# One pass of reciprocal square roots for the two normalisations of neighbouring groups

## The diff under test

The x statistics of group g+1 stop at the variance. Behind the statistics of group g's sum VectorE finishes what is left of them, waits until the x normalisation of group g+1's predecessor has read its scales, and computes both reciprocal square roots in one pass over 14 columns, followed by one shift for both. ScalarE's two normalisations wait for this one signal. The first group's x scales and the last group's z scales are still computed alone.

```diff
--- before.py
+++ after.py
@@ -77,6 +77,7 @@
 BIAS_FIRST = 3
 PER_ROUND = 28
 X_STEPS = 26
+X_STATS = 15
 STATS_STEPS = 26
 ROUTE_STEPS = 16
 PLACE_STEPS = 10
@@ -317,7 +318,7 @@
         stats_step = sem("stats_step")
         x_step = sem("x_step")
         x_scale_ready = sem("x_scale_ready")
-        z_scale_ready = sem("z_scale_ready")
+        scales_ready = sem("scales_ready")
         xn_ready = sem("xn_ready")
         xT_mm = sem("xT_mm")
         xT_ready = sem("xT_ready")
@@ -850,9 +851,12 @@
             def over_experts(a):
                 return a.unsqueeze(2).to_broadcast([P, G, E])
 
-            def rsqrt(t, a):
-
-                u, w, r = var_u[:, a, :], rs_a[:, a, :], rs[:, a, :]
+            def side(a, which):
+                return a[:, 1, :] if which == "x" else a[:, 0, :] if which == "z" else a[:, :, :].rearrange("p a s -> p (a s)")
+
+            def rsqrt(t, which):
+
+                u, w, r = side(var_u, which), side(rs_a, which), side(rs, which)
                 t.wait()
                 t.did(v.tensor_scalar(w.bitcast(I32), u.bitcast(I32), 1, None, ALU.arith_shift_right))
                 yield
@@ -870,13 +874,13 @@
                     t.did(v.scalar_tensor_tensor(out=r, in0=w, scalar=1.5, in1=r, op0=ALU.add, op1=ALU.mult))
                     yield
 
-            def shifts(a, ready):
-
-                v.scalar_tensor_tensor(out=shift[:, a, :], in0=mv[:, a, :, 0], scalar=-1.0, in1=rs[:, a, :], op0=ALU.mult, op1=ALU.mult).then_inc(ready, 1)
-
-            def x_scales(g, b, loads=1, first=False):
-
-                t = Steps(dve, x_step, X_STEPS * g)
+            def shifts(lo, hi, ready):
+
+                v.scalar_tensor_tensor(out=shift[:, lo:hi, :], in0=mv[:, lo:hi, :, 0], scalar=-1.0, in1=rs[:, lo:hi, :], op0=ALU.mult, op1=ALU.mult).then_inc(ready, 1)
+
+            def x_stats(g, b, loads=1):
+
+                t = Steps(dve, x_step, X_STEPS + X_STATS * (g - 1) if g > 0 else 0)
                 for s in range(G):
                     for h, (lo, hi) in enumerate(PARTS):
                         if s == lo:
@@ -890,13 +894,14 @@
                 t.wait()
                 t.did(v.tensor_scalar(var_u[:, 1, :], mv[:, 1, :, 1], 1.0, EPS, ALU.mult, ALU.add))
                 yield
-                if not first:
-                    dve.wait_ge(xn_ready, G * g)
-                for _ in rsqrt(t, 1):
-                    yield
-                t.wait()
-                shifts(1, x_scale_ready)
-                assert t.n == X_STEPS, t.n
+                if g == 0:
+                    for _ in rsqrt(t, "x"):
+                        yield
+                    t.wait()
+                    shifts(1, 2, x_scale_ready)
+                    assert t.n == X_STEPS, t.n
+                else:
+                    assert t.n == X_STATS, t.n
 
             def over_columns(a):
                 return a.unsqueeze(2).to_broadcast([P, PICK, P])
@@ -997,7 +1002,7 @@
                     t.did(v.copy_predicated(table[:, :, :], newer[:, :, :], psum[:, 4:4 + KD, 0:D]))
                 return t.n
 
-            first_round = edge_before + pick_round(0, edge_before, x_scales(0, 0, first=True))
+            first_round = edge_before + pick_round(0, edge_before, x_stats(0, 0))
             dve.wait_ge(n_max_ready, 1)
             most = dve.value_load(n_max[0:1, 0:1], min_val=0, max_val=ECT)
             with dve.If(most > PICK):
@@ -1111,7 +1116,7 @@
             def group(g, b, first=False, last=False, loads=1):
 
                 t = Steps(dve, stats_step, STATS_STEPS * g)
-                scales = iter(()) if last else x_scales(g + 1, 1 - b, loads)
+                scales = iter(()) if last else x_stats(g + 1, 1 - b, loads)
                 router = iter(()) if first else route(g - 1, (g - 1) % RZ)
                 places = iter(()) if g < 2 else place(g - 2, (g - 2) % RZ)
 
@@ -1159,13 +1164,15 @@
                 t.did(v.tensor_scalar(var_u[:, 0, :], mv[:, 0, :, 1], 1.0 + EPS, EPS * EPS, ALU.mult, ALU.add))
                 fill(scales)
                 fill(router)
-                for _ in rsqrt(t, 0):
-                    fill(scales)
+                for _ in scales:
+                    pass
+                if not last:
+                    dve.wait_ge(x_step, X_STEPS + X_STATS * (g + 1))
+                    dve.wait_ge(xn_ready, G * (g + 1))
+                for _ in rsqrt(t, "z" if last else "both"):
                     fill(router)
                 t.wait()
-                shifts(0, z_scale_ready)
-                for _ in scales:
-                    pass
+                shifts(0, 1 if last else 2, scales_ready)
                 for _ in router:
                     pass
                 assert t.n == STATS_STEPS, t.n
@@ -1378,7 +1385,7 @@
                     for q in range(3):
                         x_copy(g, q)
                 elif x_side:
-                    act.wait_ge(x_scale_ready, g + 1)
+                    act.wait_ge(scales_ready, g)
                     for s in range(3):
                         x_norm(g, s, b)
                     x_copy(g, 0)
@@ -1391,7 +1398,7 @@
                 if older:
                     exp_gap(g - 2)
                 if z_side:
-                    act.wait_ge(z_scale_ready, g)
+                    act.wait_ge(scales_ready, g)
                     wait_from(act, sent[(g - 1) % RZ], 16 * 2 * G * ((g - 1) // RZ))
                     for s in range(4):
                         z_norm(g - 1, s, (g - 1) % RZ)
```

## The program it belongs to

```python
def _layernorm(x, axis=-1, eps=1e-05):
    m = jnp.mean(x, axis=axis, keepdims=True)
    v = jnp.var(x, axis=axis, keepdims=True)
    return (x - m) / jnp.sqrt(v + eps)
...
x = x + gnn(_layernorm(x), edge_weight, src, dst)      # X @ W, W is 256x256, built from the edges that fall in it
x = x + ffn(_layernorm(x)[None], gamma, beta, Wr, br, W1, b1, W2, b2)[0]
...
def ffn(x, ...):                                       # E = 8 experts, K = 2 of them per row, D = 256, H = 512
    xn = (x - mu) * rsqrt(var + EPS) * gamma + beta
    logits = xn @ Wr + br
    top_vals, top_idx = top_k(logits, K)
    w = softmax(top_vals)
    y = sum over the two chosen e of w_e * (gelu(xn @ W1[e] + b1[e]) @ W2[e] + b2[e])
```

## Where the time went without the edit

| what | value |
|---|---|
| time, median of 3 runs | 1032.91 us (1032.13 to 1033.24) |
| profiled execution, its span | 1030.5 us |
| TensorE matmul busy | 902.1 us (88%) |
| VectorE busy | 738.3 us (72%), 2300 instructions |
| ScalarE busy | 635.6 us (62%) |
| GpSimd busy | 608.7 us (59%) |
| scatter to the slots (L572) | 196 instructions, 197.6 us |
| expert stage | from about 363 us to the end |

### Profiler output for the unedited kernel

The page is one execution under the profiler, slowest core; times in us unless marked ns, Lnnn a source line. Parts: engine busy times, 40 slices in busy tenths (PEclk is TensorE's granted clock), DMA queues, the critical chain, the costliest instruction groups (busy, mean ns, idle before and its releaser), DMA issues. The chain is left out here.

```text
span 1030.5 us, 25462 instructions
## 1 busy us (share of the span) xinstructions
PE 902.1 (88%) x6852; PEld 864.3 (84%) x6853; DVE 738.3 (72%) x2300; ACT 635.6 (62%) x1325; POOL 608.7 (59%) x463
## 2 busy tenths in 40 slices
PE   4658898989874189999999999999999999999991
PEld 3547777777763189999999999999999999999991
DVE  6767999999856257777777777777777777777760
ACT  2726666666651157667766677667776677766760
POOL 4131777777777614585656565656655655656553
PEclk9689898989875589999999999999999999999996
DMA  6034767777654644565545554555545554555542
GB/s 184 1 108 106 244 214 235 216 238 220 200 191 160 199 112 74 83 107 83 87 82 90 91 85 78 87 86 93 87 82 82 94 91 77 87 84 96 87 62 31
DMA packets 96200, 121.46 MB, mean 118 GB/s; under 512 B 15240, under 2 KB 73776, under 8 KB 96028
## 3 DMA queue, kind: packets, MB, share of 16 engines
q0 software_dynamic: 39904, 53.56, 30.5%
q1 hardware_dynamic: 55944, 66.55, 22.8%
q10 hardware_dynamic: 308, 0.85, 0.3%
HBM read 51.93 MB, written 68.98 MB: 117 GB/s over the span
## 5 line engine op out<-in xcount | busy, mean ns | idle before, releaser
L588 POOL DMA_INDIRECT out_dram<-ysb,yid x210 | 385.9, 1837 | 278.9 <-ACT ysb L1461 125.2
L783 PE MATMUL psum<-xh,w1s 128*128 128x256 f32 x1680 | 308.7, 284 | 0.0
L783 PEld LDWEIGHTS psum<-xh,w1s 128*128 128x128 f32 x1680 | 256.2, 189 | 0.0
L572 POOL DMA_INDIRECT slots<-arena_z,pos x196 | 197.6, 1008 | 91.6 <-issue 57.9
L796 PE MATMUL psum<-w2l,hh 128*128 x840 | 237.0, 282 | 0.0
L796 PE MATMUL psum<-w2h,hl 128*128 x840 | 236.9, 282 | 0.0
L796 PE MATMUL psum<-w2h,hh 128*128 x840 | 236.2, 281 | 0.0
L783 PE MATMUL psum<-xl,w1s 128*128 128x256 f32 x840 | 234.3, 279 | 0.0
L1247 DVE TENSOR_TENSOR hl<-hact,hh 128x512 fp32r<-128x512 f32 x210 | 145.8, 694 | 86.2 <-ACT hh L1305 85.8
L1305 ACT ACTIVATE xh<-psum 128x512 fp32r<-128x512 f32 x105 | 62.8, 598 | 200.6 <-PE psum L770 200.6
L1444 ACT ACTIVATE hact<-psum,b1T 128x256 f32<-128x256 f32 x420 | 174.8, 467 | 12.8 <-PE psum L783 2.8
(11 more groups left out here) (189 smaller groups left out, 1086.2 us busy)
## 6 DMA issues: line engine op xcount, KB each, us to landing
zin<-slots SPq DMA_DIRECT2D x105, 260.0 KB
arena_x<-in_x_dram SPq DMA_DIRECT2D x14, 512.0 KB, 5.3
out_dram<-arena_s SPq DMA_DIRECT2D x14, 512.0 KB
arena_x<-in_x_dram SPq DMA_DIRECT2D x13, 384.0 KB, 4.7
out_dram<-arena_s SPq DMA_DIRECT2D x13, 384.0 KB
stage_all<-in_L_ffn_W_dram SPq DMA_DIRECT2D x19, 256.0 KB, 3.1
out_dram<-ysb,yid POOLq DMA_INDIRECT x210, 4.3
slots<-arena_z,pos POOLq DMA_INDIRECT x196
```

Of the source, the lines that this page charges most:

```text
L572: pool.indirect_dma_start(slots[:, :], bass.IndirectOffsetOnAxis(ap=pos[b][0:n, k, s:s + 1], axis=0), zg[b][0:n, s, :], None).then_inc(sen ...
L588: pool.indirect_dma_start(out[:, :], bass.IndirectOffsetOnAxis(ap=yid[u % MB][:, n:n + 1], axis=0), ysb[u % YB][:, n, :], None, compute_op ...
L783: last = nc.tensor.matmul(bank[2 + 2 * b + q][:, m * PAIR:(m + 1) * PAIR], w1s[b][:, w, k, hb * P:(hb + 1) * P], xs[b][:, k * PAIR:(k + 1) ...
```

## Forecast, written ahead of the run

GpSimd's nearly unbroken scatters were taken to bound the routing stage; thirteen handovers of 3.5 us put positions 45 us later, 19 to 20 us hidden by lead, leaving about 25 us: 1058 us predicted, range 1044 to 1068.

## Timing with the edit

Change in run time: +5.6%.

The changed kernel takes 1090.17 us (median of 4 runs, 1089.03 to 1091.53) against 1032.52 us for the kernel before in the same runs: a ratio of 1.0556, 95% interval 1.0538 to 1.0574. It is slower by 57.7 us; the forecast was 25 us, and its range ended at 1068.

A forecast was written before the change was run, and what follows sets the result against it.

The forecast's parts named there:

- VectorE's busy time is not what the end waits for: Routing stage: VectorE runs ahead of GpSimd's scatters, so its lead counts; the change removes about 2.2 us per group.
- The second half of the loop, from z normalisation to the shift, hardly shrinks, since the last addition waits for TensorE: Loop's second half, 13.7 us before: only 0.4 us can come off, since the last addition needs TensorE's edge product.
- TensorE will be emptier in the first half of the loop, from x to z normalisation, so the loop will be 21 us and not 22.1: Loop's first half, 8.8 us before: emptier TensorE trims the closed loop from up to 22.1 us to 21.
- 3.5 us more per group: Routing loop: 21 us against 17.54 before; thirteen handovers of 3.5 us put the positions 45 us later.
- About 19 us of lead are spare: GpSimd's scatters at the last group but one: 19 to 20 us of the positions' 45 us delay is hidden by lead.
- All that follows comes with the last scatter: From routing to expert stage: GpSimd's last scatter, and all that follows, comes about 25 us later.
- The expert stage is unchanged: Expert stage, which starts behind the scatters: the stage itself stays unchanged.

## Looking back

### Why the direction was right and the size was wrong

The change makes ScalarE's normalisation of the next group's `x` wait for the statistics of this group's sum. That closes a loop through ScalarE, TensorE and VectorE, and the length of one turn, from one x normalisation to the next, sets the time ahead of the expert stage, not anybody's busy time. This is shown: with that wait alone put into the kernel before, both passes still apart, the time was 1094.73 us, 62 us above the kernel before; the changed kernel took 1090.17, 57.7 us above. The loop was 16.95 us in the mean before and is 22.68 us with the change; over twelve turns the last x normalisation comes 67.8 us later (342.84 against 275.08).

From the loop two branches lead to the expert stage, which reads rows when both are done. One is GpSimd, which scatters a group's rows in 18.25 us once VectorE has written their positions. Before, positions came faster than that; now they come slower, GpSimd waits 50.6 us for them after its first scatter (1.5 us before), and the last scatter starts 54.7 us later. The other is the stores that put filler rows behind each expert's rows, which SyncE issues behind VectorE's last routing. They end 66.9 us later, 8.7 us of that was slack, and the rest is the 58.2 us by which the expert stage begins later; that stage takes as long as before. SyncE's last wait there is for a store, 1.1 us behind the scatters. With the routing steps put behind the merged pass the last scatter of the changed kernel started 7.5 us earlier and SyncE waited for no scatter any more, but the expert stage began only 5.9 us earlier, 1.9 us of waiting for a store ahead of it; so the stores are the branch that sets it.

Point by point, as the prediction had it:

- *VectorE's busy time is not what the end waits for.* Right. VectorE lost 22.9 us of work, and the merged pass with its place was worth 4.6 us in all, by the difference to the kernel with the wait alone. The three operations of a round took 0.165 to 0.176 us in the mean on 14 columns and 0.161 to 0.163 us on 7. The Trainium skill's page "VectorE: DVE Perf Modes" (section "The TRN2 errata — SBUF-src ops pay a fixed extra latency per instruction") says that VectorE's operations on SBUF are slower by a fixed cost per instruction, not by a constant factor; the trace agrees, as twice the columns cost at most 0.013 us more.
- *The second half of the loop, from z normalisation to the shift, hardly shrinks, since the last addition waits for TensorE.* Right: 13.3 us was forecast, 13.6 measured, and the addition stood idle 0.82 us for the product.
- *TensorE will be emptier in the first half of the loop, from x to z normalisation, so the loop will be 21 us and not 22.1.* This is the step that failed, and it was turned round. By that step the half would have been 7.7 us (21 less 13.3); it is 9.1 us in the mean, and the loop 22.68. An emptier TensorE was a slower one: it came out of 5.6 us of idle time at the lower of its two clock levels (granted clock 0.50 to 0.60 in that half, 0.61 to 0.79 before), and eight edge products took 3.62 us instead of the 1.97 us that they take at the higher one. The Trainium skill's page "TensorE: Matmul & The Clock Gate" (section "HAM oscillation — how this bites in real kernels") describes this pattern for waits on DMA: a wait in each turn of a loop lowers the clock, and every turn starts cold. The trace of the changed kernel agrees, by the 3.62 against 1.97 us, though its wait is for other engines. With unread matmuls put into TensorE's idle stretches the clock stayed at 1.00, the half took 6.4 us, the loop 19.95, and the time was 1059.28 us. So 30.9 of the 57.7 us go with the lower clock, and the other 27 us stay with the clock at its higher level. Not all of the 30.9 us is a fall of the clock: in the kernel before that half took 8.3 us in the mean, and its first eight edge products 3.40 us in the turn that was read. Of the 2.7 us that the lower clock costs in a turn of the loop (9.1 less 6.4), the change added 0.8 (9.1 less 8.3); as an estimate, the rest was there before and counts only since the loop is closed.
- *3.5 us more per group.* It was 5.7. Of the 2.2 us missing, 1.7 are the step above; the rest is the old loop, which was read from one turn of 17.54 us: that was a long turn, and the mean is 16.95. And of the thirteen turns that were counted twelve are paid: the first normalisation that waits comes no later than before (71.24 against 71.44).
- *About 19 us of lead are spare.* The lead is the time by which positions are ready ahead of GpSimd. It was there, but smaller: positions came 68.4 us later and the last scatter 54.7, so 13.7 us were absorbed. The prediction measured the lead at the last group but one, but the last positions that GpSimd waits for in the changed kernel are those of the group ahead of it. There 42 scatters of 1.31 us from 285.27 end at 340, and the last one started at 355.7, so about 15 us, as an estimate.
- *All that follows comes with the last scatter.* This step failed as well: the stores of filler rows were left out, and they had 8.7 us of slack where the scatters had 13.7. With the 45 us by which the prediction had the positions later, this branch alone puts the expert stage 36 us later, not 25.
- *The expert stage is unchanged.* Right: 668.2 against 668.4 us.

The sum from the trace: 67.8 us later at the last x normalisation, 66.9 us at the end of the stores, less 8.7 us of slack, is 58.2 us at the start of the expert stage; the times of the runs differ by 57.7 us.

How far slack hides a longer loop was tried by adding three normalisations per group to the kernel before. The loop rose to 19.16 us, the stores of filler rows ended 24.6 us later, and the time rose by 15.7 us, to 1047.33: 24.6 less 8.7 is 15.9. A longer loop was free only as far as the slack of the branch that had least of it.

### What to carry to other kernels

Before two computations of neighbouring iterations are joined into one instruction, look at when the inputs of each are ready and who waits for each result: the joined one is ready with the later input, and a stage that ran ahead gets tied to the end of the one before. Price the loop that this closes by the mean of several turns, and follow every branch from it to the next stage: the one with the least slack is paid first (here 8.7 us, where the branch that was looked at had 13.7). And where a new wait empties TensorE, don't count on its work getting shorter: here it came out of the wait at the lower clock, and the half that was to shrink to 7.7 us took 9.1.

### What the runs showed of the hardware

Adding work made the changed kernel faster: 15 unread matmuls a group, about 6.9 us of TensorE's time, took 30.9 us off it; the granted clock stayed at 1.00 through both halves of the loop. It was still 27 us slower than the kernel before. The same idea at nearly twice the length, 10.18 us in a stretch of 5.6 us, cost 28.4 us over the changed kernel with the clock just as high in the whole execution (mean 0.953 against 0.952).

The clock was also low where the waits were short: in the kernel before, TensorE waited 0.73 and 1.17 us ahead of the first two sets of transposes of one group, the granted clock from that group's x normalisation to the next z normalisation was 0.61, and its first eight edge products took 3.40 us, against 3.62 us behind a wait of 5.57 us in the changed kernel.
